# One program branch in place of eight, wider score calls, and work moved between VectorE and GpSimd in a decoder layer

## The chip, the cores and the metric

The kernel runs on one core of one Trainium2 chip. The metric is device time in microseconds (us) of one execution. The engines are TensorE (PE, with its weight loads as PEld), VectorE (DVE), ScalarE (ACT), GpSimd (POOL) and SyncE (SP), which issues transfers.

## The reference

One post-norm decoder layer on `x` of 16 x 128 x 256 (batch, tokens, channels), in float32:

```
x = layernorm(x + attention(x))       # 16 heads, 4 key heads, RMS norm of heads, rope, causal softmax
x = layernorm(x + wkv(k=x, v=ctx))    # a running weighted mean along the tokens, per channel
x = layernorm(x + ffn(x))             # relu(x @ sign(up).T * up_scale) @ sign(down).T * scales, 1024 wide
```

Attention: `q`, `k`, `v` are projections of `x`; every head of 16 numbers is divided by its root mean square and rotated (rope); the scores get a causal mask; softmax; the heads are joined by `Wo`. In `wkv` the numerator and the denominator are two linear recurrences over the tokens, and their quotient is the result.

## The kernel before

The batch is worked in eight pairs of two tiles of 128 tokens. Every engine has its instructions written out by hand, in one list that interleaves steps of different pairs; a helper per step, called as `scores(p, m)` or `low_bits(p, n)`, waits on semaphores and issues. Nothing is scheduled at run time: a step runs when its engine has reached it and what it waits for is there.

A pair goes through these steps.
- Heads: `project` (PE, L275 and a bias product L281) puts q, k and v of both tiles in two PSUM banks. ACT copies the heads out to `qk` (`take_heads`, L889) and squares them (L906); DVE sums the squares (L1441), takes a Newton step on ACT's guess of the root (L1446 to L1454) and rotates: `rope_a` (L1463), `rope_b` (L1475, two halves), `rot` (L1483). POOL scales them to `qn` (L1280). ACT casts `qn` to its float16 high part (L922), DVE takes the low part (L1490) and copies swapped keys (L1497). SP then transposes the stack by DMA (`head_rows`, L233) to `rows`: 32 partitions for each of the four key heads.
- Attention: `scores` (PE) runs for two key heads at a time, m = 0 to 3 per pair. Four products of 32 rows by 512 (L314) are followed by four that add the causal mask (L321, 64 rows, 256 columns). ACT exponentiates (L929), PE multiplies by v (`products`, L341), ACT copies (L936), PE turns the result to tokens (L351), DVE divides (L1504, L1508), PE turns it to channels (L360), ACT copies (L943), PE projects (`project_out`, L367 and L371), DVE adds x (L1517).
- A norm is `moments` (DVE, L1524 and L1532), `inverse_root` (POOL, L1219 and L1222), `normed` (DVE, L1544). There are three per pair: x1, x2 and the output.
- Mixer: x1 to channels (PE, L380), exponentials (ACT, L954), times the context (POOL, L1259), scan (DVE, L1552), `mix` (DVE, L1562), logarithm and exponential for a first reciprocal (ACT, L961 and L968), `newt` (POOL, L1266), `guess` (DVE, L1610), `ny` (DVE, L1572), residual in channel layout `zT` (DVE, L1579), to tokens (PE, L389).
- FFN: x2 to channels (PE, L397), high and low float16 parts (ACT L974, DVE L1586), `ffn_up` (PE, L411) and `relu` (ACT, L982) for four slices n, high part of the hidden values (ACT, L989), low part (`low_bits`: DVE L1594 for n = 0, 1, 3 and POOL L1272 for n = 2), `ffn_down` (PE, L424), `scale_out` (DVE, L1600), residual (POOL, L1287).

Where a head gain is over a limit, the scores need a shift (`row_scores`). A flag in `guard` decides it. PE's list is cut in eight pieces, one per pair, each written twice, with the shift and without:

```
with pe.If(guard_flag[0]):
    from_scores_1(True)
with pe.Else():
    from_scores_1(False)
```

With these inputs the flag is 0, so PE takes the second body eight times. DVE has a short `If` of its own for the row maxima of each pair.

Of the kernel before, what the change touches and what calls it, by code (L numbers as in the profile page):

```python
# [19 lines left out]
NQK = H + KVH  # L20
DFF = 1024
T = 2
# [5 lines left out]
VW = 32  # L28
BR = 97
HALF = S // 2  # L30
# [10 lines left out]


def active(p):

    return 0 <= p < PAIRS


def build(nc, x, xT, ctxT, wqkv, biases, gains, wo, decay_in, first_in, up, down, up_s, down_s, out_s,
          rope_cos, rope_sin, ident_in, out):
    with ExitStack() as ctx:  # L50
# [3 lines left out]
        def sem(name):  # L54
# [3 lines left out]

        wqkv_sb = sb("wqkv_sb", [128, NC, E])
        wo_sb = sb("wo_sb", [128, NC, D])  # L60
        bias_in = sb("bias_in", [BR, E + D])
        bias_rows = sb("bias_rows", [BR, E + D], BF16)
        bias_rest = sb("bias_rest", [BR, E + D])
        ones_b = sb("ones_b", [BR, 128], BF16)
        gain_in = sb("gain_in", [128, T, H])
# [9 lines left out]
        guard = sb("guard", [128, 1], I32)  # L75
        masked_f = sb("masked_f", [128, 2, REP, HALF])
        masked = sb("masked", [128, REP, HALF], BF16)
        later_f = sb("later_f", [128, 2, 2, S])
        later = sb("later", [128, 2, S], BF16)
        up_f = sb("up_f", [128, NC, DFF])  # L80
        up_sb = sb("up_sb", [128, NC, DFF], F16)
        dn_f = sb("dn_f", [128, NJ, D])
# [27 lines left out]
        msq = sb("msq", [128, T * NQK])  # L110
        vy3 = sb("vy3", [128, T * NQK])
        rscale = sb("rscale", [128, T * NQK])
        rope_a = sb("rope_a", [128, T * NQK, HD])
        rope_b = sb("rope_b", [128, T * NQK, HD])
        rot = sb("rot", [128, T * NQK, HD])
        qn = sb("qn", [128, T * NQK, HD])
        stack = sb("stack", [128, 2, BLOCKS, KVH, 2, HD], F16)
        rows = sb("rows", [128, 2, BLOCKS, 128], F16)
        maskq_f = sb("maskq_f", [128, REP, S])
# [3 lines left out]
        probs = sb("probs", [128, T * KVH, REP, 128])  # L123
        prec = sb("prec", [128, T, H])
        att_un = sb("att_un", [128, T, REP, S])
        att = sb("att", [128, T, H, HD])
        attT_sb = sb("attT_sb", [128, NC, T, 128])
        r1 = sb("r1", [128, T, D])
        x1 = sb("x1", [128, T, D])
        stats = [sb(f"stats{n}", [128, T, 6]) for n in range(3)]  # L130
        mv = [sb(f"mv{n}", [128, T, 2]) for n in range(3)]
        veps = [sb(f"veps{n}", [128, T]) for n in range(3)]
        rstd = [sb(f"rstd{n}", [128, T]) for n in range(3)]
        ke = sb("ke", [128, NC, 2, T, SEG])
        state = sb("state", [128, 2 * NC * T * SEG + 1])
        ratio = sb("ratio", [128, NC, 2, T, S])
        lnden = sb("lnden", [128, NC, T, S])
        rec0 = sb("rec0", [128, NC, T, S])
        newt = sb("newt", [128, NC, T, S])
        guess = sb("guess", [128, NC, T, S])  # L140
        ny = sb("ny", [128, NC, T, S])
        zT = sb("zT", [128, NC, T, S])
        x2 = sb("x2", [128, 2, T, D])
        x2hi = sb("x2hi", [128, NC, T, S], F16)
        x2lo = sb("x2lo", [128, NC, T, S], F16)
        hid = sb("hid", [128, NJ, T * S])
        hid_hi = sb("hid_hi", [128, NJ, T * S], F16)
        hid_lo = sb("hid_lo", [128, NJ, T * S], F16)
        o3 = sb("o3", [128, T, D])
        r3 = sb("r3", [128, T, D])  # L150
        outb = sb("outb", [128, 2, T, D])

        names = dict(
                        qkv_mm=1, scores_mm=8, pv_mm=8, un_tr=2, attT_tr=1, wo_mm=1, x1T_tr=1, zT_tr=1, x2T_tr=1, up_mm=4, dn_mm=4,
            rows_mm=8, rows_max=8, max_tr=1, shift_done=1,
            qk_out=1, v_out=1, sq_done=1, ssum_done=1, ln_rms=1, y0_done=1, ysq_done=1, vy_done=1, msq_done=1, vy3_done=1, ny0_done=1,
# [5 lines left out]
            x2hi_done=1, x2lo_done=1, hid_done=8, hidhi_done=4, lo0_done=1, lo1_done=1, lo2_done=1, lo3_done=1,  # L162
            o3_done=1, r3_done=1, bn3=2, ag3=2, ve3=1, rs3=1, out_done=2)

        PJ, AC, WO, X1, ZT, X2, DN = 2, 5, 0, 4, 2, 5, 0
        PV = (1, 5)
        UP = (5, 5, 3, 3)
        SC = (6, 0, 6, 6)
        sems = {n: sem(n) for n in names}
        moved = {n: (sem(n + "0"), sem(n + "1")) for n in ("xT_in", "x_in", "ctx_in", "rows_in", "stored")}  # L170
        project_in = sem("project_in")
        bias_in_done = sem("bias_in_done")
        norm_in = sem("norm_in")
        params_in = sem("params_in")
        ffn_in = sem("ffn_in")
        bias_ready = sem("bias_ready")
        ones_ready = sem("ones_ready")
        bias_ones = sem("bias_ones")
        pads_ready = sem("pads_ready")
        masks_ready = sem("masks_ready")  # L180
        guard_ready = sem("guard_ready")
        ident_done = sem("ident_done")
        setup_dve = sem("setup_dve")
        setup_act = sem("setup_act")
        up_ready = sem("up_ready")
        dn_ready = sem("dn_ready")

        def done(eng, name, p, k=None):

            eng.wait_ge(sems[name], p * names[name] + (names[name] if k is None else k))  # L190

        def freed(eng, name, p, back=1, k=None):

            if p >= back:
                done(eng, name, p - back, k)

        def landed(eng, name, p):

            if p >= 0:
                eng.wait_ge(moved[name][p % 2], 16 * (p // 2 + 1))  # L200

        def alone(eng):
# [3 lines left out]
        norm_consts = [(cos_sb[:], rope_cos), (sin_sb[:], rope_sin),  # L206
                       (gain_in[:, 0, :], gains.partition_broadcast(128)),
                       (gain_in[:, 1, :], gains.partition_broadcast(128))]
        consts = [(wo_sb[:], wo), (tdec[:], decay_in), (tfirst[:], first_in), (ups_sb[:], up_s),
                  (dsc_b[:], down_s.partition_broadcast(128)), (osc_b[:], out_s.partition_broadcast(128))]  # L210
        NORM_IN = 16 * len(norm_consts)
        PARAMS = 16 * len(consts)
        GUARD_SET = 5
        MIXER_SET = 9
        MASKS = 12
# [1682 lines left out]
```

## Time and profile before

| | us |
|---|---|
| median of three runs | 250.2 |
| lowest, highest | 246.92, 252.26 |
| profiled execution | 246.58 |
| its span, first to last instruction | 244.7 |

The rows below come from one profiled execution. In the page an engine is followed by its busy time, its share of the span and "x" with its number of instructions. In a timeline a row has start, time, engine, line, operation, what is written and from what, and in brackets how long the engine stood idle before it and what released it; "issue" as a releaser is time in which the engine waited for nothing that the profile shows. In a list by line, "x32 | 32.5, 1022 |" is the number of instructions, their busy time in us and the mean of one in ns. Windows give busy us of each engine, then PEclk, the clock that TensorE was granted, as a share of 2.4 GHz.

### The profile page before, as it was taken

How to read it: one execution, taken by the hardware profiler on the slowest of the kernel's cores; microseconds unless marked ns; L12 is line 12 of the kernel's file. 1: busy time of each engine (PE TensorE's matmuls, PEld its weight loads, DVE VectorE, ACT ScalarE, POOL GpSimd, SP SyncE). 2: the span in 40 equal slices, each digit the busy share in tenths (PEclk: the TensorE clock that was granted, in tenths of full speed). 3: DMA queues.
4: the chain of work that ended last, by engine and by line, in shares of the span. 5: the costliest groups of instructions: out<-in, count | busy, mean ns of one | idle time of the engine just before them, and what ended most of it. 6: DMA issues, size and time to landing. Idle time of an engine off the chain costs nothing. (4 is left out here: it accounts for less than half of the span.)

```text
span 244.7 us, 3879 instructions
## 1 busy us (share of the span) xinstructions
PE 192.7 (79%) x1240; PEld 112.3 (46%) x1240; DVE 184.9 (76%) x399; ACT 135.3 (55%) x250; POOL 88.6 (36%) x109
## 2 busy tenths in 40 slices
PE   2675988969849994998979969996999776296960
PEld 1232133433322650664736626573377564174840
DVE  3788396856793596299997967999659998999542
ACT  1534659844626193658679527763667663346630
POOL 8330220140342023134242644375135554347152
PEclk9979659996895696799999988998699999979996
DMA  6598031041210070102401410032021001001111
GB/s 197 203 384 116 3 75 38 16 117 45 88 47 3 0 144 12 46 1 87 68 3 26 126 48 3 1 119 83 0 88 43 0 4 43 0 3 43 43 43 43
DMA packets 19207, 15.00 MB, mean 61 GB/s; under 512 B 14307, under 2 KB 14563, under 8 KB 18918
## 3 DMA queue, kind: packets, MB, share of 16 engines
q1 hardware_dynamic: 15856, 9.71, 14.5%
q10 hardware_dynamic: 3318, 4.83, 6.5%
q8 instruction: 24, 0.39, 0.7%
q14 instruction: 9, 0.07, 0.1%
HBM read 9.29 MB, written 2.10 MB: 47 GB/s over the span
## 5 line engine op out<-in xcount | busy, mean ns | idle before, releaser
L929 ACT ACTIVATE probs<-banks 128x1024 f32<-128x1024 f32 x32 | 32.5, 1022 | 22.1 <-PE banks L321 21.7
L314 PE MATMUL banks<-rows 32*128 32x512 f16 x128 | 24.5, 466 | 18.7 <-issue 15.5
L982 ACT ACTIVATE hid<-banks,ups_man 128x256 f32<-128x256 f32 x64 | 26.9, 473 | 18.9 <-PE banks L411 18.8
L424 PE MATMUL banks<-dn_sb,hid_hi 128*128 128x256 bf16 x128 | 30.8, 281 | 5.6 <-DVE hid_lo L1594 4.5
L275 PE MATMUL banks<-wqkv_sb,xT_sb 128*128 128x384 f32 x64 | 28.6, 601 | 8.1 <-DMA wqkv_sb<-wqkv_dram 4.6
L411 PE MATMUL banks<-x2hi,up_sb 128*128 128x256 f16 x128 | 31.3, 283 | 4.6 <-DVE x2lo L1586 3.5
L411 PE MATMUL banks<-x2lo,up_sb 128*128 128x256 f16 x128 | 30.9, 281 | 0.0
L424 PE MATMUL banks<-dn_sb,hid_lo 128*128 128x256 bf16 x128 | 30.6, 279 | 0.0
L1280 POOL TENSOR_TENSOR qn<-rot,rscale 128x640 f32<-128x640 f32 x8 | 11.2, 1403 | 43.9 <-DVE rscale L1454 40.6
L1266 POOL TENSOR_TENSOR newt<-ratio,rec 128x512 f32<-128x512 f32 x8 | 11.2, 1404 | 35.3 <-ACT rec L968 35.3
L275 PEld LDWEIGHTS banks<-wqkv_sb,xT_sb 128*128 128x128 f32 x64 | 14.7, 242 | 18.9 <-issue 10.6
L1552 DVE TENSOR_TENSOR_SCAN state<-dec_sb,ke 128x1032 f32<-128x1032 f32 x8 | 19.4, 2426 | 4.8 <-POOL ke L1259 4.6
L341 PE MATMUL banks<-probs,v_sb 128*32 128x512 f32 x128 | 20.5, 718 | 1.8 <-ACT probs L929 1.8
L989 ACT ACTIVATE hid_hi<-hid 128x512 f16<-128x512 f32 x32 | 19.8, 631 | 0.5 <-DVE r L1517 0.3
L1222 POOL TENSOR_TENSOR rstd<-veps,half_neg 128x2 f32<-128x2 f32 x24 | 19.1, 795 | 2.0
L1594 DVE TENSOR_TENSOR hid_lo<-hid,hid_hi 128x512 f16<-128x512 f32 x24 | 17.7, 743 | 2.8 <-ACT hid_hi L989 2.8
L424 PEld LDWEIGHTS banks<-dn_sb,hid_hi 128*128 128x128 f16 x128 | 12.8, 100 | 12.4 <-issue 5.0
L314 PEld LDWEIGHTS banks<-rows 32*128 32x128 f16 x128 | 4.0, 96 | 30.8 <-issue 22.8
L1287 POOL TENSOR_TENSOR r<-o,x 128x512 f32<-128x512 f32 x8 | 11.0, 1378 | 18.0 <-DVE o L1600 15.2
L1272 POOL TENSOR_TENSOR hid_lo<-hid,hid_hi 128x512 f16<-128x512 f32 x8 | 10.4, 1296 | 19.8 <-ACT hid_hi L989 19.8
L411 PEld LDWEIGHTS banks<-x2hi,up_sb 128*128 128x128 f16 x128 | 12.9, 101 | 10.0 <-DVE x2lo L1586 4.3
L1219 POOL TENSOR_SCALAR veps<-mv 128x2 f32<-128x2 f32 x24 | 8.7, 361 | 21.6 <-DVE mv L1532 20.7
(107 smaller groups left out, 390.1 us busy)
## 6 DMA issues: line engine op xcount, KB each, us to landing
out_dram<-outb SPq DMA_DIRECT2D x8, 256.0 KB, 2.0
xT_sb<-xT_dram ACTq DMA_DIRECT2D x6, 256.0 KB, 2.7
x_sb<-x_dram ACTq DMA_DIRECT2D x6, 256.0 KB, 2.7
ctxT_sb<-ctxT_dram ACTq DMA_DIRECT2D x6, 256.0 KB, 3.0
up_f<-up_dram SPq DMA_DIRECT2D x1, 1024.0 KB, 8.9
dn_f<-down_dram SPq DMA_DIRECT2D x1, 1024.0 KB, 10.6
xT_sb<-xT_dram SPq DMA_DIRECT2D x2, 256.0 KB, 3.5
x_sb<-x_dram SPq DMA_DIRECT2D x2, 256.0 KB, 6.9
```

Of the source, the lines that this page charges most:

```text
L275: nc.tensor.matmul(banks[:, PJ + t, 0:E], xT_sb[:, p % 2, c, t, :], wqkv_sb[:, c, :], start=(c == 0), stop=False)
L314: nc.tensor.matmul(banks[:, SC[m] + s], q[r:r + VW, kb, :], q[r:r + VW, HB * t:HB * t + REP, :].rearrange("p j s -> p (j s)"), start=(k == ...
L341: nc.tensor.matmul(banks[r:r + VW, PV[t], :], v_sb[:, p % 2, t, g, :], probs[:, KVH * t + g].rearrange("p j s -> p (j s)"), start=True, st ...
L411: mm = nc.tensor.matmul(banks[:, UP[n], s * T * S:(s + 1) * T * S], up_sb[:, c, j * 128:(j + 1) * 128], part[:, c, :, :].rearrange("p t s ...
L424: mm = nc.tensor.matmul(banks[:, DN, t * D:(t + 1) * D], part[:, j, t * S:(t + 1) * S], dn_sb[:, j, :], start=(j == 0 and t == 0 and m == ...
L929: nc.scalar.activation(probs[:, KVH * (m // 2) + m % 2:KVH * (m // 2) + m % 2 + 3:2].rearrange("p n j s -> p n (j s)"), banks[:, SC[m]:SC[ ...
L982: nc.scalar.activation(hid[:, j, :], banks[:, UP[n], (j % 2) * T * S:(j % 2 + 1) * T * S], ACT.Relu, scale=ups_man[:, j:j + 1]).then_inc(s ...
L989: nc.scalar.activation(hid_hi[:, 2 * n:2 * n + 2], hid[:, 2 * n:2 * n + 2], ACT.Copy)\
L1222: nc.gpsimd.tensor_tensor(rstd[n][:], veps[n][:], half_neg[:], ALU.pow)\
L1266: nc.gpsimd.tensor_tensor(newt[:], ratio[:, :, 1], rec0[:], ALU.mult).then_inc(sems["newt_done"], 1)
L1552: nc.vector.tensor_tensor_scan(state[:, 1:2 * W + 1], dec_sb[:].rearrange("p c a t s -> p (c a t s)"), ke[:].rearrange("p c a t s -> p (c ...
L1594: nc.vector.tensor_tensor(hid_lo[:, 2 * n:2 * n + 2], hid[:, 2 * n:2 * n + 2], hid_hi[:, 2 * n:2 * n + 2], ALU.subtract).then_inc(sems[f"l ...
```

## The change

The whole order of all engines is written anew, and with it the PSUM banks of each step (tables by pair in place of constants) and the number of buffers.
- PE has one branch, ahead of `project(2)`; the plain body is the first of the two.
- `scores(p, t)` takes all four key heads of a tile at once, in four banks, and the mask comes in quarters of 32 rows.
- Rope reads q and k where the projection left them, in PSUM; the copy to `qk` is gone. ACT squares from PSUM as well.
- The mixer's `ny` is turned to tokens, and the residual is taken there, `z = x1 - ny`, in SBUF; before, `zT` was formed in channels and then turned into PSUM.
- The table `ON` says for each pair whether DVE (V), POOL (G) or ACT (A) does a step. POOL now does most first and second norms, a part of the casts, rope sums, low parts and all numerators (`num_by_rec`); DVE does some of the head scaling, context products, denominators and residual sums.
- Loads of x and ctx are issued by SP in place of ACT.

```diff
-            with pe.If(guard_flag[0]):
-                from_scores_0(True)
-            with pe.Else():
-                from_scores_0(False)
...
+            with pe.If(plain):
+                from_scores(False)
+            with pe.Else():
+                from_scores(True)
...
-            def scores(p, m, guarded):
+            def scores(p, t, guarded):
...
+                for k, kb in enumerate((HB * t + REP, T * HB + t)):
+                    for g in range(KVH):
+                        r = VW * g
+                        nc.tensor.matmul(banks[:, b[g]], q[r:r + VW, kb, :],
+                                         q[r:r + VW, HB * t:HB * t + REP, :].rearrange("p j s -> p (j s)"),
+                                         start=(k == 0), stop=False)
+                mm = [None] * KVH
+                for h in range(S // QTR):
+                    for g in range(KVH):
+                        r = VW * g
+                        mm[g] = nc.tensor.matmul(banks[:, b[g]].rearrange("p (j s) -> p j s", j=REP)
+                                                 [:, :, h * QTR:(h + 1) * QTR], later[r:r + VW, h, :], masked[r:r + VW],
+                                                 start=False, stop=(h == S // QTR - 1 and not guarded))
...
-                nc.vector.tensor_tensor(rope_a[:], qk[:, p % 2], cos_sb[:].unsqueeze(1).to_broadcast([128, T * NQK, HD]),
-                                        ALU.mult).then_inc(sems["cos_done"], 1)
+                q = banks[:, PJ[p]:PJ[p] + T, 0:QK].rearrange("p t (h d) -> p t h d", d=HD)
+                nc.vector.tensor_tensor(rot[:, p % ROPE_N].rearrange("p (t h) d -> p t h d", t=T), q,
+                                        cos_sb[:].unsqueeze(1).unsqueeze(1).to_broadcast([128, T, NQK, HD]), ALU.mult)\
+                    .then_inc(sems["cos_done"], 1)
...
-                nc.vector.tensor_tensor(zT[:].rearrange("p c t s -> p (c t s)"), banks[:, X1],
-                                        ny[:].rearrange("p c t s -> p (c t s)"), ALU.subtract)\
-                    .then_inc(sems["z_done"], 1)
+                nc.vector.tensor_tensor(z[:, p % Z_N].rearrange("p t d -> p (t d)"), x1[:, p % X1_N].rearrange("p t d -> p (t d)"),
+                                        banks[:, YT[p]], ALU.subtract).then_inc(sems["z_done"], 1)
...
+        ON = dict(
+            rot_done="GVVGVGGG",
+            qn_done="VGGVGVGV",
+            hi_done="GGGGGAAA",
+            lo_done="GGVVVGGG",
+            x1_done="GGGGGGVG",
+            kv_done="GGGGGVGV",
+            newt_done="GGGVVGGV",
+            x2_done="GGGGGGVV",
+            hi0_done="GAAAAAAG",
+            lo0_done="GVVVVVVV",
+            hi1_done="AAAAAAAG",
+            lo1_done="GGGGGGGV",
+            hi2_done="AAAAGGAG",
+            lo2_done="VGGVGGVV",
+            hi3_done="AAAAAAGA",
+            lo3_done="GGGGGVGV",
+            r3_done="GVVGVGGV",
+            out_done="VVGVVVGV")
```

On PE, before, this is the end of pair 0's plain body and the second branch. The names are tiles; `rows` are the transposed heads and `att_un` the unscaled attention.

```order
L314 MATMUL banks<-rows 128x512 x4
L321 MATMUL banks<-masked,later 128x4x64 x4
L341 MATMUL banks<-probs,v_sb 32x512 x4
L351 MATMUL banks<-id_f,att_un 128x128 x4
L275 MATMUL banks<-wqkv_sb,xT_sb 128x384 x4
L281 MATMUL banks<-bias_rows,ones_b 128x384 x2
L351 MATMUL banks<-id_f,att_un 128x128 x4
L806 UNCONDITIONAL_BRANCH
L808 COMPARE_AND_BRANCH
```

On PE, of the change, this is the only branch, the third projection behind it, the first scores call and what follows it.

```order
L556 TENSOR_LOAD flags
L556 ISA x2
L812 COMPARE_AND_BRANCH
L388 MATMUL banks<-wqkv_sb,xT_sb 128x384 x4
L394 MATMUL banks<-bias_rows,ones_b 128x384 x2
L427 MATMUL banks<-rows 128x512 x8
L434 MATMUL banks<-masked,later 128x4x32 x16
```

The seven later branches are gone, and a scores call has grown from four and four products to eight and sixteen.

On DVE, of the change, this is the stretch ahead of the first transposed rows: head scaling of pair 0, rope of pairs 1 and 2, and in their midst the copy of swapped keys (L1572) that finishes the stack of pair 0.

```order
L1556 TENSOR_TENSOR qn<-rot,rscale 128x640
L1528 TENSOR_TENSOR rot<-banks,cos_sb 128x640
L1542 TENSOR_TENSOR rope_b<-banks,sin_sb 128x40x8 x2
L1528 TENSOR_TENSOR rot<-banks,cos_sb 128x640
L1572 COPY stack<-stack 128x8x16 x2
```

Before, low part and swapped keys of pair 0 stood directly behind pair 0's rope and the small constants; now a rope product of pair 2 stands ahead of the copy.

On POOL, before, a stretch of the middle (`r` is the last residual, `rstd` the inverse root):

```order
L1280 TENSOR_TENSOR qn<-rot,rscale 128x640
L1287 TENSOR_TENSOR r<-o,x 128x512
L1219 TENSOR_SCALAR veps<-mv 128x2
L1222 TENSOR_TENSOR rstd<-veps,half_neg 128x2
L1259 TENSOR_TENSOR ke<-ke,ctxT_sb 128x2x2x128
L1272 TENSOR_TENSOR hid_lo<-hid,hid_hi 128x512
L1266 TENSOR_TENSOR newt<-ratio,rec 128x512
```

On POOL, of the change, a stretch of the middle:

```order
L1286 CAST hid_hi<-hid 128x512
L1292 TENSOR_TENSOR hid_lo<-hid,hid_hi 128x512 x2
L1235 TENSOR_SCALAR x<-r,mv,rstd 128x256 x2
L1281 TENSOR_TENSOR ratio<-ratio,rec 128x2x256
L1223 TENSOR_SCALAR veps<-mv 128x2
L1226 TENSOR_TENSOR rstd<-veps,half_neg 128x2
L1270 TENSOR_TENSOR ke<-ke,ctxT_sb 128x2x2x128
```

Casts (L1286), normalising steps (L1235) and numerators (L1281) have come to POOL, and more of the low parts.

## Rows read from the trace of the kernel before

**Rows 1.** The page: span, and busy time of each engine.
```profile
span 244.7 us, 3879 instructions
PE 192.7 (79%) x1240; PEld 112.3 (46%) x1240; DVE 184.9 (76%) x399; ACT 135.3 (55%) x250; POOL 88.6 (36%) x109
```
**Rows 2.** Waits of PE: what waited, for whom; us, times, longest.
```profile
PE banks L314 <- issue: 15.5, 7, 3.3
```
**Rows 3.** Timeline of PE: first products after the fourth branch.
```profile
73.87 1.04 PE L314 MATMUL banks<-rows 32*128 32x512 f16 x4 [3.06 <-issue]
```
**Rows 4.** Timeline of PE: one scores call and the next step.
```profile
101.97 0.60 PE L314 MATMUL banks<-rows 32*128 32x512 f16 x4
102.51 0.39 PE L321 MATMUL banks<-masked,later 64*128 64x256 bf16 x4
102.83 0.28 PE L411 MATMUL banks<-x2hi,up_sb 128*128 128x256 f16 x1
```
**Rows 5.** Windows: length, busy of each engine, PEclk; three of five stretches, sum of all.
```profile
56.60:63.40 6.80, 6.80 (x33) 1.97 (x32) 6.36 (x9) 4.44 (x7) 0.52 (x1) 0.50 0.05 9
73.70:83.90 10.20, 10.03 (x35) 4.05 (x36) 5.34 (x6) 3.89 (x6) 1.24 (x2) 0.50 0.01 2
94.20:101.00 6.80, 5.99 (x29) 2.61 (x30) 1.81 (x7) 1.60 (x4) 1.27 (x1) 0.50 0.12 41
...
sum 34.00, PE 32.73 PEld 13.22 DVE 20.72 ACT 15.14 POOL 5.56; mean PE 6.55 PEld 2.64 DVE 4.14 ACT 3.03 POOL 1.11
```
**Rows 6.** Windows of other stretches: PE, PEld, DVE (third), ACT, POOL, PEclk.
```profile
0.00:38.00 38.00, 25.43 (x89) 10.33 (x90) 25.09 (x58) 17.61 (x33) 12.36 (x24) 0.82 0.55 163
40.00:50.00 10.00, 9.71 (x68) 4.25 (x69) 8.80 (x26) 7.67 (x13) 1.28 (x1) 1.00 0.19 43
...
85.00:95.00 10.00, 6.59 (x48) 3.84 (x47) 9.32 (x20) 8.41 (x16) 2.65 (x3) 0.96 0.50 93
105.00:130.00 25.00, 22.54 (x163) 14.21 (x162) 24.76 (x50) 17.23 (x33) 8.54 (x9) 1.00 0.17 39
225.00:244.70 19.70, 11.37 (x96) 8.89 (x96) 9.55 (x23) 7.81 (x16) 7.12 (x9) 0.90 0.10 40
```
**Rows 7.** Timeline of PE: the first scores product of all.
```profile
24.80 0.60 PE L314 MATMUL banks<-rows 32*128 32x512 f16 x4 [2.92 <-DMA rows<-stack]
```
**Rows 8.** DVE by line and shape: count, busy us, mean ns, idle before.
```profile
L1594 DVE TENSOR_TENSOR hid_lo<-hid,hid_hi 128x512 f16<-128x512 f32 x24 | 17.7, 743 | 2.8 <-ACT hid_hi L989 2.8
L1562 DVE SCALAR_TENSOR_TENSOR ratio<-ke,now_gain,state 128x512 f32<-128x512 f32 x16 | 14.0, 915 | 0.1
L1544 DVE TENSOR_SCALAR x<-banks,mv,rstd 128x256 f32<-128x256 f32 x16 | 8.0, 539 | 2.4 <-POOL rstd L1222 2.3
L1544 DVE TENSOR_SCALAR outb<-r,mv,rstd 128x256 f32<-128x256 f32 x16 | 6.8, 467 | 1.2 <-POOL rstd L1222 1.2
L1610 DVE TENSOR_TENSOR guess<-ratio,rec 128x512 f32<-128x512 f32 x8 | 6.7, 839 | 0.0
L1483 DVE TENSOR_TENSOR rot<-rope_a,rope_b 128x640 f32<-128x640 f32 x8 | 6.5, 817 | 0.0
L1490 DVE TENSOR_TENSOR stack<-qn,stack 128x640 f16<-128x640 f32 x8 | 6.5, 815 | 5.3 <-ACT stack L922 5.3
```
**Rows 9.** Single lines: shortest, median, longest in ns; L1579 alone reads PSUM.
```profile
L1610 DVE TENSOR_TENSOR guess<-ratio,rec x8: 678/692/1427, 62.8 to 215.7; 128x512 f32<-128x512 f32 x8
L1562 DVE SCALAR_TENSOR_TENSOR ratio<-ke,now_gain,state x16: 739/745/1654, 59.9 to 212.0; 128x512 f32<-128x512 f32 x16
L1579 DVE TENSOR_TENSOR zT<-banks,ny x8: 679/686/691, 68.3 to 218.1; 128x512 f32<-128x512 f32 x8
```
**Rows 10.** POOL by line and shape, two of its groups.
```profile
L1266 POOL TENSOR_TENSOR newt<-ratio,rec 128x512 f32<-128x512 f32 x8 | 11.2, 1404 | 35.3 <-ACT rec L968 35.3
L1246 POOL CAST maskq_sb<-maskq_f 128x512 bf16<-128x512 f32 x1 | 0.6, 615 | 0.1
```
**Rows 11.** Timeline of POOL and DVE: one meeting of the two.
```profile
181.03 1.26 POOL L1266 TENSOR_TENSOR newt<-ratio,rec 128x512 f32<-128x512 f32 x1 [4.01 <-ACT rec L968]
...
181.41 1.43 DVE L1610 TENSOR_TENSOR guess<-ratio,rec 128x512 f32<-128x512 f32 x1
```

More of the change, by code:

```diff
@@ L252, in _ @@
+            done(sp, "kv_done", 3)
+            load_ctx(5)
+            done(sp, "r1_done", 4)
+            load_x(7)
+            done(sp, "kv_done", 4)
+            load_ctx(6)
+            done(sp, "kv_done", 5)
+            load_ctx(7)
             store(0)
-            head_rows(7)
             store(1)
@@ new lines, in from_scores @@
+                done(pe, "att_done", 3, 1)
+                project_out(2)
+                done(pe, "sin_done", 6)
+                scores(4, 1, guarded)
+                done(pe, "r1_done", 2)
+                mixed_to_tokens(0)
+                done(pe, "probs_done", 4, 3)
+                project(7)
+                products(4, 1)
+                done(pe, "z_done", 0)
+                attention_to_channels(3)
+                x1_to_channels(2)
+                attention_to_tokens(4, 1)
+                project_out(3)
@@ L611, in from_scores_5 @@
+                x2_to_channels(0)
+                done(pe, "r1_done", 3)
+                done(pe, "att_done", 4, 1)
                 if guarded:
@@ L687, in from_scores_6 @@
[L687 to L701 removed]
+                done(pe, "probs_done", 6, 2)
@@ new lines, in _ @@
+            rope_sum(4)
+            with dve.If(guarded):
+                row_maxima(3)
+            newton_rms(4)
+            done(dve, "rscale_done", 4)
+            head_sums(5)
+            attend_norm(1, 1)
+            low_heads(4)
+            newton_rms(5)
+            residual(0)
+            swap_keys(4)
+            moments(0, 0)
+            done(dve, "v_out", 5)
+            rope_cosines(5)
+            residual(1)
+            rope_sines(5)
+            attend_norm(2, 0)
+            moments(0, 1)
@@ L1666, in _ @@
+            attend_norm(2, 1)
+            scale_heads(5)
+            scan(0)
+            with dve.If(guarded):
+                row_maxima(4)
+            head_sums(6)
+            mix(0)
+            swap_keys(5)
+            done(dve, "attT_tr", 2)
+            attend_norm(3, 0)
+            done(dve, "ratio_done", 0)
+            scan(1)
+            done(dve, "v_out", 6)
+            rope_cosines(6)
+            rope_sines(6)
+            newton_rms(6)
+            residual(2)
             refine(0)
-            head_sums(4)
+            moments(0, 2)
@@ new lines, in _ @@
+            attend_norm(4, 0)
+            done(dve, "v_out", 7)
+            rope_cosines(7)
+            newton_rms(7)
+            residual(3)
+            rope_sines(7)
+            with dve.If(guarded):
+                row_maxima(5)
+            moments(0, 3)
+            refine(1)
+            scale_heads(7)
+            attend_norm(4, 1)
+            add_mixed(1)
+            scan(2)
+            with dve.If(guarded):
+                row_maxima(6)
+            moments(1, 1)
+            swap_keys(7)
@@ new lines, in _ @@
+            mix(2)
+            residual(4)
+            low_x2(0)
+            moments(0, 4)
+            attend_norm(5, 0)
+            attend_norm(5, 1)
+            done(dve, "ratio_done", 2)
+            scan(3)
+            with dve.If(guarded):
+                row_maxima(7)
+            refine(2)
+            done(dve, "ny_done", 2)
+            mix(3)
+            add_mixed(2)
+            low_bits(0, 2)
+            moments(1, 2)
+            den_by_rec(3)
+            residual(5)
+            refine(3)
```

2087 lines of the change are left out of this document (1015 added, 1072 removed).

## The prediction, made before the changed kernel was run

> **What bounds the kernel now.** I read the views in this order: busy shares, TensorE's waits, the windows around its longest waits, and then the windows of the stretches between them. The profiled execution has a span of 244.7 us; TensorE (PE) is busy for 192.7 of it, VectorE (DVE) for 184.9, ScalarE (ACT) for 135.3, GpSimd (POOL) for 88.6 [rows 1]. Two engines near 77% could both be the bound, so the stages decide.
>
> PE's longest wait by far is 15.5 us in seven pieces ahead of the first scores product of a pair, and its releaser is "issue": nothing that the profile shows was late [rows 2]. At those seven places the code has `pe.If(guard_flag)`. One of them is shown: PE stops after 70.8 us and starts again at 73.87, and the four products then take 1.04 us [rows 3] where the same four take 0.60 later [rows 4]. The reader is to see two prices there. The jump costs up to 3 us, and after the jump the clock is low: five stretches of together 34.0 us that begin at such a gap have a granted clock of 0.50, that is 1.2 GHz [rows 5]. PE is busy for 32.7 of these 34.0, so about half, 17 us, is what the low clock cost. DVE is busy for only 20.7 of them.
>
> Between those stretches DVE is the full engine: 24.76 of 25 us from 105 to 130, 9.32 of 10 from 85 to 95, 8.80 of 10 from 40 to 50 [rows 6]. So the kernel alternates: after a branch it is PE's, otherwise DVE's. Taking away only the branches would hit DVE's wall at once, and both have to fall.
>
> **One branch.** Eight jumps become one. The first of the eight cost nothing, since PE waited for the transposed rows then anyway [rows 7]; the one that is left stands earlier, ahead of `project(2)`. Six gaps fall away in full and one of 0.48 us: 15 us. With the cause of the low clock gone, up to 17 us more. The remaining branch: the plain body now comes first, so PE falls into it instead of jumping over the guarded body. Trace bounds: 0 to the longest gap, 3.3 us [rows 2]; I take 0. If it costs 3.3, `project(2)` is late, and in DVE's order `swap_keys(0)` stands behind `rope_cosines(2)`, so the first transposed rows are late too.
>
> The Trainium skill (Advanced Engine Details and Errata, section Control Flow Timing) gives a compare-and-branch about 108 ns. By that seven of them would be worth 0.8 us in place of 15; the trace disagrees with gaps of up to 3.3 us, and the measurement decides.
>
> **Four groups per call.** Now a call multiplies two groups (four 32-row products, 0.54 us from start to next start) and masks them (four 64-row products, 0.32 us): 0.86 us, twice per tile [rows 4]: 1.72. The change does eight row products on four row groups and sixteen mask products of 128 columns. If four groups run side by side as two do now, the rows take 0.54 again and the masks about 0.35: 0.9 us. If nothing more runs side by side, 1.72. I take 0.9, since the four products that stand in one row there are two rounds of two and take no longer than two rounds. Sixteen calls: 16 x 0.8 = 13 us of PE, bound below by 0.
>
> The Trainium skill (TensorE: Matmul & The Clock Gate, section "Wait — 56ns, not 53.3ns?") has 62 ns per product where the sequencer decodes in software. By that 24 products take 1.5 us, 13 us shrink to about 4 and PE's sum ends 9 us later; no row here shows such a pace.
>
> **DVE's list.** From the diff and its table `ON` (which engine does which pair), with the rows' durations [rows 8]:
> - rope sums and low halves of the heads to POOL for five pairs of eight each: 10 x 0.82 = -8.2; head scaling comes for four pairs: 4 x 0.82 = +3.3 (price of the equal-sized sum).
> - normalising: of 16 first ones 14 go, 14 x 0.425 = -6.0 (the price of the third ones, which are alike); of the second ones all 16 at 0.5 go and 4 come back at 0.425, since they now read SBUF: -6.3; of the third, 4 go: -1.7.
> - `num_by_rec` goes to POOL altogether: -6.7. Low bits: 24 become 14, -10 x 0.74 = -7.4.
> - context product, denominator and residual sum come for 2, 3 and 4 pairs: 9 x 0.69 = +6.2 (the undisturbed 512-wide product).
> - rope from PSUM and `add_mixed` in token layout keep count and width: 0. An operand in PSUM costs no more: a median of 686 ns against 692 [rows 9]. The ACT copies that fall away are 0 as well, ACT has 109 us free [rows 1].
>
> Sum -26.8: 184.9 becomes 158.1 us.
>
> The loads of x and ctx leave ACT's queue for SP's, where transposes now stand behind waits: `head_rows(4)` behind `r1_done` of pair 0, `head_rows(5)` behind `kv_done` of pair 0. PE comes to the scores of pair 4 after `x1_to_channels(0)` and to those of pair 5 after `x2_to_channels(0)`, which need the same steps, so I take 0; without that cover PE would wait some 3 us, as for the first rows [rows 7].
>
> **What POOL gives back.** Its two-operand operations rise from 40 to 97 (counted in the order). A 512-wide one takes about 1.4 us, a cast 0.62, and a normalising step of 256, which POOL has not done so far, lies between half a cast and half a product, 0.3 to 0.7; I take 0.5, nearer the cast, as it has one wide operand [rows 10]. Rope sums and low halves add 14, head casts 4, thirty normalising steps 15, numerators 11, low bits with their casts 18, and what goes to DVE takes 18 away: 88.6 + 44 = 133 us. At the bounds of the normalising step it is 127 or 139: not the bound. But DVE and POOL exclude each other: at 181.03 POOL starts a 1.26 us product, DVE's next one starts at 181.41 and takes 1.43 us, not 0.69 [rows 11]. Only operations that read SBUF suffer; those with a PSUM operand keep 679 to 691 ns, while the others reach 1427 and 1654 [rows 9]. Mean less median, times count, is 8 x (839 - 692) = 1.2 us for the first and 16 x (915 - 745) = 2.7 for the last of eight such DVE groups, 11.5 us in all [rows 8, 9]. That is 0.29 us for each of POOL's 40; for 97 it is 28. DVE's own exposed operations fall from 136 to 83, since rope and others now read PSUM: 28 x 83/136 = 17. About 7 is in the 158.1 already: 158.1 + 10 = 168 us. Bounds: 158 (no more than now) and 179 (28).
>
> **The sum.** DVE's idle time: 38 - 25.1 = 12.9 us in the first 38, 19.7 - 9.6 = 10.1 in the last 19.7 [rows 6]; start and end keep their chains, so both stay. In between the undisturbed stretches idle 1.2 + 0.7 + 0.2 of 45 us, 5%; of some 142 us that is 7. 168 + 13 + 10 + 7 = 198 us. PE's own sum: 244.7 - 15 - 17 - 13 = 199.7. Two near-equal limits seldom meet perfectly, so I take 200 us of span. The profiled execution took 246.58 us for its 244.7, so 202. The median of the runs shown is 250.2, they go from 246.92 to 252.26, all above the profiled one; I carry 1%: 204 us.
>
> **The rivals.**
> - PE keeps its low clock. All scores and attention now come before most of the FFN, whose dense products filled PE's pauses; the clock falls again. For it: three of the five low stretches [rows 5], 23.8 us, lie before 101 us, where little FFN is done. If the front keeps these, 12 us come back; if they double, 24: span 212 to 224, or 216 to 228 us; I name 220. Against it: each one begins at a branch.
> - The gap is not the jump. If "issue" hides something else, the gaps and the clock stay and only 13 us of PE fall: 232, about 236 us. Against it: all seven stand at the branch. The 108 ns of the page named above would lead here.
> - Collisions do not grow and the middle idles 3%: 158 + 13 + 10 + 5 = 186, about 190 us.
> - The other side: POOL's 97 operations take the shared path from DVE so often that each costs 0.8 us instead of 0.29. Then DVE has 151 + 78 = 229, and 260 us of span, slower. It decides from 0.66 us each. For it: single collisions cost 0.7 to 0.9 us. Against it: most of the 40 now hit nothing.
>
> **How the numbers follow.** The forecast (span 190 to 215 with the bounds 158 and 179, up to 11 us more if the middle idles 12% like 40 to 50, and 3.3 for the branch) gets 0.60, and stands for 193 to 219 us. PE's clock 0.15, the unmoved gap 0.08, no collisions 0.10, slower 0.05, and 0.02 for something near no change. About 2% is what a measurement of this kernel can tell from no change. Faster by more than that: 0.91; within: 0.04; slower: 0.05. The range of 189 to 228 us leaves out the unmoved gap, the slower case and some of the fastest.
>
> **What would show it.** Right: no "issue" wait of 2 us or more ahead of scores; a granted clock of 1.0 through most of the middle; a scores call near 0.9 us; DVE busy for about 168 us and over 90% between 40 and 180; its groups with SBUF operands with means some 20% over their medians. Wrong: PE busy at 0.50 in the front (first rival), sixteen mask products over 1 us, DVE far above 180 us busy, or DVE waiting long for POOL's normalised rows.

## The result, and the profile after

The changed kernel takes 231.24 us (median of 10 executions, 229.49 to 232.76); the kernel before, on the same chip, 250.11. The ratio is 0.931, with a 95% interval of 0.926 to 0.937. The ratios here and below compare fast executions alone, without those in a slower state (over 1.5% above the fastest of the same kernel), so they are not the quotients of the medians. The change is faster by 7%, where 18% were forecast, and the time is 3 us above the range. The profiled execution took 231.61 us, its span is 229.7.

The page of the changed kernel: span, busy times, GpSimd's busy tenths in 40 slices, and the shares of the chain that ended last, by engine and by line.

```profile
span 229.7 us, 3936 instructions
PE 166.8 (73%) x1368; PEld 112.1 (49%) x1368; DVE 172.1 (75%) x353; ACT 124.0 (54%) x234; POOL 169.0 (74%) x164
...
POOL 6253532123996869979997985999599999999853
...
POOL 42%; DVE 18%; issue 17%; PE 12%; DMA 5%; ACT 3%; SPq 2%; POOLq 0%; DVEq 0%
POOL x L1235 16%; POOL rstd L1226 6%; POOL veps L1223 4%; PE banks L388 3%; POOL ratio L1281 3%; POOL newt L1276 3%; DMA osc_b<-out_s_dram 3%; DVE hid_lo L1674 3%; POOL hid_lo L1292 3%; POOL ke L1270 3%; PE banks L427 2%; DVE ratio L1631 2%; DMA rows<-stack 2%; PE banks L455 2%; POOL outb L1235 2%
```

Against [rows 1], PE fell from 192.7 to 166.8 us and DVE from 184.9 to 172.1, both about as forecast. POOL rose from 88.6 to 169.0, where 133 were forecast. From the eleventh slice on it stands at 9 in most slices; the 74% of the whole span hide that, since POOL is busy for only 19.8 of the first 55 us, as the windows show.

Windows of the changed kernel (length; busy time of PE, PEld, DVE, ACT, POOL; PEclk; DMA share; GB/s):

```profile
0.00:55.00 55.00, 38.72 (x309) 20.11 (x309) 39.95 (x103) 33.34 (x58) 19.75 (x31) 0.88 0.52 146
55.00:205.00 150.00, 113.94 (x947) 81.25 (x944) 113.73 (x213) 83.57 (x161) 131.54 (x112) 0.92 0.13 34
205.00:229.70 24.70, 14.10 (x119) 10.75 (x116) 18.37 (x39) 7.08 (x16) 17.69 (x22) 0.93 0.17 66
```

In the middle 150 us, PE and DVE are both busy for 114 and POOL for 131.5. What do they wait for? The waits of the changed kernel (engine and line, releaser: us in total, times, longest):

```profile
ACT ke L915 <- PE banks L496: 16.6, 6, 4.7
...
PE banks L514 <- POOL x L1235: 14.7, 6, 4.0
...
PE banks L427 <- DMA rows<-stack: 10.6, 1, 10.6
...
PE banks L496 <- POOL x L1235: 10.0, 6, 4.5
```

The 15.5 us of "issue" ahead of the scores [rows 2] are gone. In their place PE waits 24.7 us in twelve pieces for normalised rows of POOL, at the two transposes that need them (L496 for x1, L514 for x2), and ACT waits behind the first of them. The 10.6 us ahead of L427 belong to the first scores call, which starts only 1.85 us later than before, at 26.65 in place of 24.80 [rows 7]. Line L1235 is POOL's normalising step; its shortest, median and longest times in ns:

```profile
L1235 POOL TENSOR_SCALAR x<-r,mv,rstd x14: 1213/1424/3145, 57.0 to 177.0; 128x256 f32<-128x256 f32 x14
L1235 POOL TENSOR_SCALAR x<-z,mv,rstd x12: 1214/1254/3522, 91.7 to 183.3; 128x256 f32<-128x256 f32 x12
L1235 POOL TENSOR_SCALAR outb<-r,mv,rstd x4: 1213/1216/1731, 202.4 to 224.1; 128x256 f32<-128x256 f32 x4
```

No step took under 1.21 us; the prediction gave it 0.5, with 0.7 as the upper bound. The mean is 1.59 (by line and shape 14 x 1.592, 12 x 1.685 and 4 x 1.344 us, 47.8 us together). Thirty of them at 0.5 would be 15, so this one price is 33 of the 36 us by which POOL missed (the other terms together the remaining 3).

Timeline of DVE, POOL and PE around one such wait:

```profile
129.49 2.30 DVE L1621 TENSOR_TENSOR_SCAN state<-dec_sb,ke 128x1032 f32<-128x1032 f32 x1
130.08 2.74 POOL L1235 TENSOR_SCALAR x<-z,mv,rstd 128x256 f32<-128x256 f32 x1
130.08 4.57 POOL L1235 TENSOR_SCALAR x<-z,mv,rstd 128x256 f32<-128x256 f32 x2
...
134.70 1.12 PE L514 MATMUL banks<-id_f,x 128*128 128x128 f32 x4 [3.84 <-POOL x L1235]
```

The first step of the two takes 2.74 us in place of 1.21: it starts 0.59 us into a scan of DVE that goes on for 1.71 us more. PE stands still for 3.84 us behind the pair. Its four transposes then take 1.12 us where four of the same shape take 0.60 to 0.66 elsewhere. The Trainium skill (SBUF — State Buffer, section Who interferes with whom) says that a DVE instruction with two SBUF inputs contends with a GpSimd instruction that reads SBUF; this meeting agrees with it.

So the theory after the result, yet to be tested, was: the price of the normalising step on POOL is the mis-sized term, it makes POOL the bound from 55 us on, and the rest of the sum stands. Rivals: the hand-made order with its long chains holds the time whatever POOL's load is; the late start or the low clock does it; or collisions alone.

### The profile page after: what moved, and what is told of

Its sections match the earlier page's. It is cut to its first block, busy times and chain, and to the rows that moved or that the text cites. A ratio compares the mean times of both kernels' runs of the same rounds, so it can differ in the third digit from the quotient of the medians.

```text
span 229.7 us, 3936 instructions
## 1 busy us (share of the span) xinstructions
PE 166.8 (73%) x1368; PEld 112.1 (49%) x1368; DVE 172.1 (75%) x353; ACT 124.0 (54%) x234; POOL 169.0 (74%) x164
## 4 chain that ended last, share of the span: by engine, by line
POOL 42%; DVE 18%; issue 17%; PE 12%; DMA 5%; ACT 3%; SPq 2%; POOLq 0%; DVEq 0%
POOL x L1235 16%; POOL rstd L1226 6%; POOL veps L1223 4%; PE banks L388 3%; POOL ratio L1281 3%; POOL newt L1276 3%; DMA osc_b<-out_s_dram 3%; DVE hid_lo L1674 3%; POOL hid_lo L1292 3%; POOL ke L1270 3%; PE banks L427 2%; DVE ratio L1631 2%; DMA rows<-stack 2%; PE banks L455 2%; POOL outb L1235 2%
## 5 line engine op out<-in xcount | busy, mean ns | idle before, releaser
L388 PE MATMUL banks<-wqkv_sb,xT_sb 128*128 128x384 f32 x64 | 26.8, 570 | 5.2 <-DMA wqkv_sb<-wqkv_dram 4.7
L1292 POOL TENSOR_TENSOR hid_lo<-hid,hid_hi 128x512 f16<-128x512 f32 x18 | 27.0, 1520 | 0.2
L1235 POOL TENSOR_SCALAR x<-r,mv,rstd 128x256 f32<-128x256 f32 x14 | 22.2, 1592 | 6.0 <-DVE z L1661 5.8
L1235 POOL TENSOR_SCALAR x<-z,mv,rstd 128x256 f32<-128x256 f32 x12 | 20.2, 1685 | 0.4 <-DVE r L1687 0.2
L427 PE MATMUL banks<-rows 32*128 32x512 f16 x128 | 11.1, 424 | 12.3 <-DMA rows<-stack 10.6
L514 PE MATMUL banks<-id_f,x 128*128 128x128 f32 x32 | 6.0, 317 | 15.9 <-POOL x L1235 14.7
L455 PE MATMUL banks<-probs,v_sb 128*32 128x512 f32 x128 | 17.3, 631 | 0.0
L947 ACT ACTIVATE hid_hi<-hid 128x512 f16<-128x512 f32 x25 | 15.5, 635 | 2.3 <-PE banks L546 2.0
L1249 POOL TENSOR_TENSOR qn<-rot,rscale 128x640 f32<-128x640 f32 x4 | 5.1, 1276 | 14.9 <-DVE rscale L1517 14.9
L1631 DVE SCALAR_TENSOR_TENSOR ratio<-ke,now_gain,state 128x512 f32<-128x512 f32 x16 | 15.9, 1033 | 0.0
```

What stands on the lines that cost most here:

```text
L388: nc.tensor.matmul(banks[:, b + t, 0:E], xT_sb[:, p % XT_N, c, t, :], wqkv_sb[:, c, :], start=(c == 0), stop=False)
L455: nc.tensor.matmul(banks[r:r + VW, PV[p][t], :], v_sb[:, p % V_N, t, g, :], probs[:, (T * p + t) % PROBS_N, g].rearrange("p j s -> p (j s) ...
L1235: nc.gpsimd.tensor_scalar(to[:, t], rows_of[:, t, :], mv[n][:, p % MV_N, t, 0:1], rstd[n][:, p % MV_N, t:t + 1], ALU.subtract, ALU.mult).t ...
L1292: nc.gpsimd.tensor_tensor(hid_lo[:, 2 * n:2 * n + 2], hid[:, p % HID_N, 2 * n:2 * n + 2], hid_hi[:, 2 * n:2 * n + 2], ALU.subtract).then_i ...
L1631: nc.vector.scalar_tensor_tensor(ratio[:, c].rearrange("p a t s -> p (a t) s"), ke[:, p % KE_N, c].rearrange("p a t s -> p (a t) s")[:, :, ...
```

## Experiments

Times of the kernel before beside these runs were 247.5 to 249.7 us, so ratios to it are compared with the 0.931 of the changed kernel.

**The normalising cut short, in part.** In POOL's `normed`:

```
+ w = 16 if n < 2 and p >= (X1_N, X2_N)[n] else D
- nc.gpsimd.tensor_scalar(to[:, t], rows_of[:, t, :], ...)
+ nc.gpsimd.tensor_scalar(to[:, t, 0:w], rows_of[:, t, 0:w], ...)
```

> The changed kernel, with 22 of GpSimd's 30 normalising steps (all but the first ones of each buffer and those of the output) cut to 16 of their 256 columns; order, waits and everything else stay. The other columns keep old values, so this leaves work out. Theory (GpSimd's price: a step took 1.6 us where 0.5 was forecast, and GpSimd became the bound): GpSimd's busy time falls by 22 x (1.6 - 0.25) = 30 us, from 169 to about 139, its waits at TensorE's transposes (L496 and L514) fall from 25 us to under 10, and the time from 231 to 203 to 212, which is about what was forecast. Rival (the order and the chain of dependent steps hold the time, not GpSimd's load): 222 or more. Rival (the later first scores and the half clock): 225 or more, since neither changes.

The edit in fact reached 16 steps and not 22, since there are two buffers of x1 and three of x2. Measured: 223.93 us, ratio 0.902 (0.895 to 0.909), 3% below the changed kernel. Page:

```profile
PE 169.0 (77%) x1368; PEld 113.7 (52%) x1368; DVE 173.1 (78%) x353; ACT 123.9 (56%) x234; POOL 156.1 (71%) x164
```

POOL lost 13 us and the time 7, and PE's waits at the two transposes fell from 24.7 to 12.9 us. The direction is the theory's, but the time lies far above its 203 to 212 and in the range of the rival of the order (222 or more). With 16 steps in place of 22 the run does not decide.

**Three forms of the step.**

```
  if n == 0: nc.gpsimd.tensor_scalar(..., mean, None, ALU.subtract)
  if n == 1: nc.gpsimd.tensor_scalar(..., 0.0, 1.0, ALU.subtract, ALU.mult)
  # n == 2 as before
```

> The changed kernel with GpSimd's normalising steps in three forms: first norm (14 steps) one operation with one pointer scalar (it subtracts the mean and does not scale), second norm (12 steps) two operations with constants in place of the pointers (0 and 1), the output's 4 as they are; the values are wrong by that. If each arithmetic operation costs a pass over the columns: shortest steps of 0.62, 1.21 and 1.21 us, and the time falls by 14 x 0.6 to 14 x 0.9, to 219 to 225. If the pointer scalars cost: about 0.9, 0.5 and 1.21 us, and 214 to 222. If it is the instruction's fixed price: all about 1.2 us, and 231.

Measured: 220.77 us (one execution), with POOL 159.3 us busy: 10 us of POOL less, 10 us of time less. The three forms, shortest, median and longest:

```profile
L1236 POOL TENSOR_SCALAR x<-r,mv x14: 917/924/2847, 57.2 to 167.9; 128x256 f32<-128x256 f32 x14
L1239 POOL TENSOR_SCALAR x<-z x12: 1065/1224/2477, 88.7 to 173.4; 128x256 f32<-128x256 f32 x12
L1242 POOL TENSOR_SCALAR outb<-r,mv,rstd x4: 1203/1211/1731, 191.5 to 213.3; 128x256 f32<-128x256 f32 x4
```

The time lies in the ranges of the first two expectations, and none of the three fits the forms whole. Constants in place of the two pointers shorten the shortest step to 1.07 us from 1.20 or 1.21, and leave the median at 1.22, so the pointers are a small part of the price at most. One operation with one pointer takes 0.3 us less than two with two, and not half.

**The normalising cut short everywhere**, so that POOL has the load that was forecast, and the order stays:

```
- nc.gpsimd.tensor_scalar(to[:, t], rows_of[:, t, :], ...)
+ nc.gpsimd.tensor_scalar(to[:, t, 0:16], rows_of[:, t, 0:16], ...)
+ nc.vector.memset(x1[:], 0.5)      # and x2, outb: once, at the start
```

> The changed kernel with all 30 normalising steps of GpSimd cut to 16 of 256 columns (0.42 us at the least each, near the 0.5 that the prediction gave the whole step); VectorE fills the three buffers once at the start so that the rest of them holds something; this leaves work out. So GpSimd stands at the load that was forecast: 169 - 30 x (1.6 - 0.45) = 134 us, with VectorE at 173 plus about 3 for the fills. If the price of the step was all that failed: 176 + about 30 idle at start and end = 203 to 209. If the load explains only a part, and the made order with its long chain (moments, two root steps on GpSimd, normalising, transposes) holds the rest: 213 to 222.

Measured: 210.06 us, ratio 0.851 (0.842 to 0.860). The page, one line of the step, windows, and PE's waits for POOL's normalised rows:

```profile
span 208.4 us, 3939 instructions
PE 162.6 (78%) x1368; PEld 110.3 (53%) x1368; DVE 175.9 (84%) x356; ACT 123.9 (59%) x234; POOL 145.4 (70%) x164
```

```profile
L1235 POOL TENSOR_SCALAR x<-r,mv,rstd x14: 423/432/2352, 55.9 to 160.3; 128x16 f32<-128x16 f32 x14
```

```profile
55.00:205.00 150.00, 123.53 (x1055) 89.42 (x1054) 131.55 (x245) 89.79 (x174) 125.35 (x132) 0.94 0.16 42
...
0.00:38.00 38.00, 22.11 (x168) 11.58 (x168) 31.17 (x76) 21.19 (x39) 16.77 (x28) 0.87 0.64 193
38.00:188.70 150.70, 129.35 (x1114) 89.92 (x1107) 129.82 (x248) 98.04 (x186) 116.39 (x121) 0.94 0.17 42
188.70:208.40 19.70, 11.19 (x97) 8.77 (x94) 14.90 (x34) 4.69 (x11) 12.20 (x17) 0.87 0.15 56
```

```profile
PE banks L514 <- POOL x L1235: 3.2, 3, 1.9
PE banks L496 <- POOL x L1235: 2.8, 2, 2.4
```

This run settles most. With the step at 0.42 us alone and 0.66 on average (19.9 us for the thirty), 21 of the 27 us between forecast and result are gone (20 by the ratios), one us beyond the first expectation and 3 below the second. PE's waits at the two transposes fell from 24.7 to 6.0 us. DVE is the fuller engine again, by little: 131.6 against 125.4 us in the middle 150.

Neither the clock nor the start held the 21 us. The granted clock is 0.92 over the span (0.91 in the changed kernel); over all executions it is 0.92 to 0.95 here and 0.89 to 0.92 there, but the changed kernel's own executions, with clocks 0.03 apart, differ by 3.3 us at most, so the clock is at most a small part of it. The first scores wait as long as there (PE waits 10.7 us for the rows).

DVE's total looks like the forecast's, 175.9 us busy and 32.5 idle against 168 and 32, but that is luck in part. In the stretch between the first 38 and the last 19.7 us DVE idles for 20.9 us, where the sum had 7, and at the two ends for 11.6 where it had 23. What the run does not separate is how the long step acts: as load on POOL, or as length of the chain from the moments by the root to the transposes. Cutting it short reduces both.

The short step and the full one also give a price per column: (1213 - 423) / 240 = 3.3 ns, over some 0.37 us that do not depend on width (an estimate from these two widths).

**The normalising on VectorE.** All 30 steps go from POOL's list into DVE's, two items behind their moments, with one wait more on PE (`done(pe, "ek_done", 2)`). A first version without that wait gave no time: nothing then ordered a write of PE after ACT's read of the same PSUM bank, which POOL's order had covered.

```
- x1_done="GGGGGGVG", x2_done="GGGGGGVV", out_done="VVGVVVGV"
+ x1_done="VVVVVVVV", x2_done="VVVVVVVV", out_done="VVVVVVVV"
```

> The changed kernel with all 30 normalising steps of GpSimd on VectorE, two items behind the moments that they need (one wait added on TensorE, for keys that GpSimd's order had covered); the reciprocal roots stay on GpSimd. Cutting 16 of the steps short took 13 us off GpSimd and 7 off the time, so GpSimd's load carries time at about half its size. Theory (GpSimd's price is the mis-sized term, and it is the bound until its load falls to VectorE's): GpSimd 169 - 48 = 121 us, VectorE 172 + 30 x 0.45 = 185 us, time 200 to 213. Rival (the hand-made order: a step that is late by its place in the list holds the others whatever the load): the roots still queue on GpSimd and VectorE is fuller: 218 to 232.

Measured: 221.56 us, ratio 0.893 (0.884 to 0.901): 4% faster than the changed kernel, but outside the theory's 200 to 213 and in the rival's 218 to 232. Page and the middle window:

```profile
PE 164.8 (75%) x1368; PEld 111.2 (51%) x1368; DVE 191.3 (87%) x383; ACT 124.3 (57%) x234; POOL 124.4 (57%) x134
```

```profile
55.00:205.00 150.00, 120.20 (x1017) 86.90 (x1016) 141.35 (x260) 88.23 (x171) 99.25 (x96) 0.94 0.15 38
```

DVE is busy for 141 of the middle 150 us: it is the bound here. It rose by 19.2 us, 0.64 for each of the 30 steps and not 0.45, and its idle time is 28 us, so 191 + 28 = 219. POOL lost 45 us and the time 10: the work has no free place on DVE either, and the run does not tell the theory from the rival.

**The normalising on ScalarE.** The 26 steps of x1 and x2 as a scaled copy:

```
+ nc.scalar.activation(to[:, t], rows_of[:, t, :], ACT.Identity, bias=shift, scale=rstd)
```

> The changed kernel with GpSimd's 13 normalisings of x1 and x2 (26 steps) on ScalarE, as scale and bias of a copy; the bias (minus the mean times the root) is one more 128x2 step of VectorE each, 13 x 0.2 us; the output's 4 steps stay on GpSimd. Theory (GpSimd's price): GpSimd 169 - 42 = 127 us, ScalarE 124 + 26 x 0.45 = 136, VectorE 175, no engine over 175, so 197 to 212. Rival (order): ScalarE's list is in order too, and a normalising that waits for a root on GpSimd holds the exponentials behind it: 218 to 235.

Measured: 230.25 us, ratio 0.926 (0.917 to 0.936): no better than the changed kernel, and the rival's number. Page, and two of PE's waits:

```profile
PE 166.8 (73%) x1368; PEld 111.9 (49%) x1368; DVE 177.1 (77%) x366; ACT 136.7 (60%) x260; POOL 127.1 (55%) x138
```

```profile
PE banks L516 <- ACT x L916: 13.0, 5, 5.5
...
PE banks L498 <- ACT x L916: 6.0, 4, 2.3
```

ACT and PE at the longest of these waits, and DVE's bias step for it:

```profile
129.92 0.16 DVE L1617 SCALAR_TENSOR_TENSOR shiftb<-mv,rstd 128x2 f32<-128x2 f32 x1
...
134.49 0.63 ACT L932 ACTIVATE newt<-ratio 128x512 f32<-128x512 f32 x1 [2.16 <-DVE ratio L1647]
135.02 1.08 ACT L916 ACTIVATE x<-z,shiftb,rstd 128x256 f32<-128x256 f32 x2
...
136.15 1.12 PE L516 MATMUL banks<-id_f,x 128*128 128x128 f32 x4 [5.47 <-ACT x L916]
```

No engine is busy for more than 77% of the span, and a step on ACT takes 0.6 us. Yet PE waits 19 us for it at the same two transposes. At the longest wait the bias was ready at 130.08, but the step stands in ACT's list behind a logarithm that waits for DVE until 134.49. So POOL's load fell by 42 us and the time by one: a load that fits is not enough. Where the step stands in an in-order list can cost as much as its price on POOL did.

**VectorE relieved.** From the kernel with the normalising on DVE: the output's first four normalisings to ACT, six low-bits steps to POOL (`lo0_done="GGGGGGGV"`), three high-bits steps of the last pair to ACT.

> The kernel with the normalising on VectorE (221.6 us, VectorE 191 us busy and 28 to 29 of every 30 us from 55 to 205), with VectorE relieved: the output's first four normalisings as a scaled copy on ScalarE (one 128x2 step on VectorE each for the bias), six of the low-bits steps on GpSimd, and the last pair's first three high-bits steps on ScalarE in place of GpSimd. VectorE 191 - 8 x 0.64 + 4 x 0.2 - 6 x 0.92 = 181 us, GpSimd 124 + 6 x 1.4 - 3 x 0.65 = 131. If VectorE is the bound there, 181 + 28 = 209 (206 to 213). If it is the order: 217 to 223.

Measured: 227.3 us, ratio 0.922 (0.913 to 0.931): slower than its parent by 6 us and outside both expectations. DVE did fall to 186.1 us, but two of the moved steps made PE wait:

```profile
141.83 0.37 PE L547 MATMUL banks<-dn_sb,hid_hi 128*128 128x256 bf16 x1 [4.71 <-POOL hid_lo L1314]
...
184.77 0.37 PE L547 MATMUL banks<-dn_sb,hid_hi 128*128 128x256 bf16 x1 [6.99 <-POOL hid_lo L1314]
```

The first stood behind a reciprocal root that waits for DVE, the second was one of four low-bits steps in a row, 5.7 us together, behind a cast of 2.0.

**The same, with those steps moved:** one goes ahead of the root, and the fourth and fifth pair's go back to DVE.

> The balanced kernel (227.3 us), in which TensorE waited 4.7 and 7.0 us for two of the low-bits steps that had been put on GpSimd: one stood behind a reciprocal root that waits for VectorE, the other behind three more low-bits steps and a cast. The first is put ahead of that root; the fourth and fifth pair's steps go back to VectorE; the rest stays. VectorE 186 + 2 x 0.9 = 188 us, GpSimd 126. If single steps in a wrong place cost the whole of their waits: 227 - 12 = 215 (213 to 219). If the balance is not what matters: 222 to 228.

Measured: 221.7 us, ratio 0.904 (0.886 to 0.921). PE's waits for POOL's low-bits steps fell from 12.1 to 2.8 us, and 5.6 of the expected 12 us came back, which is not clear of noise as the intervals of the two ratios overlap. The kernel stands level with the one that has all normalising on DVE:

```profile
PE 164.7 (75%) x1368; PEld 109.7 (50%) x1368; DVE 186.9 (85%) x375; ACT 130.0 (59%) x245; POOL 125.9 (57%) x135
```

DVE, with 186.9 us busy and 33 idle, is the fullest engine here as well. The time lies between the two expectations, and neither is settled by it.

**One branch, alone.** In the kernel before, one `If` around all eight pieces; the plain way is still the one jumped to.

```
  with pe.If(guard_flag[0]):
      from_scores_0(True)
+     from_scores_1(True)   # ... to 7
  with pe.Else():
      from_scores_0(False)
+     from_scores_1(False)  # ... to 7
```

> The kernel before with one branch around all eight pairs in place of eight, the plain way still the one that is jumped to; nothing else. The first two terms of the prediction taken alone: 15 us of gaps and 17 us of half clock go, 250 - 32 = 218 (216 to 222). Rival (the gaps covered work that VectorE and ScalarE had to do anyway, and the half clock comes back behind other waits): only part of it shows, 228 to 240. Rival (the gap is not the jump): 247 or more.

Measured: 224.23 us, ratio 0.896 (0.887 to 0.906). That is 24.6 us of the 32 for this one edit, 2 us above its expected range and below the rival's, and faster than the whole change. Windows:

```profile
55.00:175.00 120.00, 108.39 (x825) 67.33 (x824) 114.65 (x237) 85.77 (x160) 54.93 (x57) 1.00 0.21 55
175.00:223.00 48.00, 31.34 (x241) 24.27 (x238) 34.06 (x73) 20.65 (x43) 21.09 (x26) 0.89 0.07 28
sum 223.00, PE 181.39 PEld 108.93 DVE 185.02 ACT 134.95 POOL 90.56; mean PE 60.46 PEld 36.31 DVE 61.67 ACT 44.98 POOL 30.19
```

From 55 to 175 the granted clock is full throughout, and DVE is busy for 114.65 of 120 us. Seven branches go, the low clock of the middle goes with them, and DVE is the full engine there: 185 busy + 38 idle = 223.

**Two groups per call.** The changed kernel with its score products ordered in two pairs of groups:

```
+ for pair in ((0, 1), (2, 3)):
      for k, kb in ...: for g in pair: ...
      for h in range(S // QTR): for g in pair: ...
```

> The changed kernel with the products of a scores call two groups at a time (first groups 0 and 1, then 2 and 3) in place of four; the same products. If four groups at once is what made the call cheap: TensorE's busy time rises from 167 by 12 to 20 us, back to 179 to 187, and a call with the clock up goes from about 0.9 to 1.5 to 1.7 us; as GpSimd is the bound, the time rises by less, 231 to 236. If the quarter masks alone did it: TensorE 165 to 171 and 230 to 232.

Measured: 235.72 us, ratio 0.951 (0.941 to 0.960), 2% above the changed kernel. One call and the start of what follows it, first in the changed kernel and then here, and the page here:

```profile
43.99 0.61 PE L427 MATMUL banks<-rows 32*128 32x512 f16 x8
44.44 0.39 PE L434 MATMUL banks<-masked,later 32*128 32x128 bf16 x16
44.76 1.06 PE L455 MATMUL banks<-probs,v_sb 128*32 128x512 f32 x8
```

```profile
46.22 0.60 PE L429 MATMUL banks<-rows 32*128 32x512 f16 x4
46.66 0.22 PE L435 MATMUL banks<-masked,later 32*128 32x128 bf16 x2
46.67 0.39 PE L429 MATMUL banks<-rows 32*128 32x512 f16 x2
...
47.11 0.38 PE L435 MATMUL banks<-masked,later 32*128 32x128 bf16 x8
47.43 1.06 PE L456 MATMUL banks<-probs,v_sb 128*32 128x512 f32 x8
```

```profile
PE 174.5 (75%) x1368; PEld 116.9 (50%) x1368; DVE 171.4 (74%) x353; ACT 124.2 (53%) x234; POOL 166.9 (72%) x164
```

From start to next start a call takes 0.77 us with four groups and 1.21 with two pairs of groups. Sixteen times 0.44 is 7.0 us, and PE's total rises by 7.7. So four groups at once, in place of one pair after the other, are worth that much at least. It is less than the expected 12 to 20, and a call does not go back to the 1.72 us that a tile took before [rows 4]: the rows of the second pair start at 46.67 beside the masks of the first at 46.66, so the run does not keep four groups wholly apart. How much of the rest is due to the quarter masks is not shown. The time rises by 4.5 us.

## Why the prediction was wrong, point by point

- **One branch: 15 us of gaps and 17 of low clock.** Right in mechanism: no "issue" gap stands ahead of the scores now, and alone the edit is worth 24.6 us. That it is under 32 fits DVE as the full engine of that run's middle (114.65 of 120 us), as the prediction said of taking away only the branches. The branch that is left shows no wait, as taken. The 108 ns of a compare-and-branch in the Trainium skill (Advanced Engine Details and Errata, section Control Flow Timing) are far from what the run with one branch gives back.
- **A scores call at 0.9 us.** Right: 0.77 us with the clock up, from 1.72 for the same tile before. Sixteen calls make 15 us, where 13 were forecast. At least 7 of them come from four groups at once, as the run with two pairs shows.
- **DVE at 168 us, with 158 and 179 as bounds.** 172.1, and 172.7 in the run with short steps without its 3.2 us of fills. The list and the growth by collisions were sized about rightly: mean less median, times count, comes to about 18 us in the changed kernel, where 17 were forecast. The 97 operations behind that 17 are not all two-operand ones, as the prediction has it: they are 55 of those, 30 normalising steps and 12 casts. The sign "over 90% between 40 and 180" failed: DVE is busy for 104.8 of these 140 us (75%), and for 119.5 (85%) with the short steps. The operations that read PSUM kept their length (`r`, `z` and `x2lo` at 678 to 684 ns).
- **The step that failed: "a normalising step of 256, which POOL has not done so far, lies between half a cast and half a product, 0.3 to 0.7; I take 0.5".** It takes 1.21 us undisturbed and 1.59 on average. Neither row it was taken from was of the same kind: the cast and the product [rows 10] each do one operation on tensors, and a tensor with two scalars costs POOL 3.3 ns per column, more than the product's 2.5 (1.26 us for 512).
- **What hung on it: "At the bounds of the normalising step it is 127 or 139: not the bound."** POOL was at 169, and PE waited 24.7 us for it at the transposes. With the step at 0.66 us on average these waits are 6.0 us and the kernel takes 210. So the mis-sized term is worth 21 of the 27 us; whether it acts as POOL's load or as length of the chain is open. The 6 us that are left were not taken apart. Of what the runs show, 3.2 us are the fills of that run, the first scores come a us later than before, and DVE's idle time between the ends is 20.9 us, where the sum had 7 and allowed 11 more.
- **The rivals.** None was POOL as the bound, though "DVE waiting long for POOL's normalised rows" stood among the signs of being wrong; the engine that waited was PE. The low clock came back in part (0.92 from 55 to 205, against 1.00 from 55 to 175 with one branch alone), but the run with short steps has nearly the same clock there (0.94) and is 21 us faster. On POOL the prediction gave collisions no price: its thirty steps took 47.8 us, where thirty of the shortest would be 36.4. One such meeting is shown above; that the others are of its kind is not shown.
- **The order.** The sum treats the engines' lists as if they would close up. The runs with the normalising on ScalarE and with the moved low-bits steps show PE waiting 5 to 7 us at a time for a single step in a wrong place. How much of the 231 us is order and not load stays open beyond the 21 us that the short steps gave back.

## What to carry to other kernels

Before work goes to an engine that has room, time the very form of instruction that will run there, in one row: with no row of that kind, rows of other kinds bound nothing from above, and the range must reach to the point where that engine becomes the bound. Here thirty steps at 1.59 us in place of 0.66 cost 21 of the 46 us that were forecast as gain. Then look where the step will stand in its engine's list. Then try the parts apart: one branch alone gave 10%, the whole change 7%, and the whole change with the normalising on VectorE 11%, which is not clear of the 10%.

## What was not expected of the hardware

- The shortest GpSimd `TENSOR_SCALAR` of 128x256 float32 takes 1.21 us with two operations and two pointers, 0.92 with one of each, and 0.42 with two when only 16 columns wide. The same step takes 0.6 us on ScalarE and, at its median, 0.4 on VectorE.
- A GpSimd step that starts in the middle of a scan of VectorE took 2.74 us in place of 1.21.
